# Routing steps in other slots of the attention bodies, and scatters two by two

**Profiler page.** How to read it: one execution, slowest core, us unless ns; L and a number is a source line. 1 busy time by engine, 2 the same in 40 slices (tenths; PEclk the granted TensorE clock), 3 DMA queues, 4 the chain that set the end, 5 groups by cost and what they waited for, 6 DMA issues and landing times. The chain is left out here.

```text
span 1446.3 us, 41628 instructions
## 1 busy us (share of the span) xinstructions
PE 1355.4 (94%) x13880; PEld 972.9 (67%) x13880; DVE 1036.1 (72%) x2553; ACT 932.6 (64%) x1940; POOL 483.7 (33%) x655
## 2 busy tenths in 40 slices
PE   2999999999999999999999968999999999999996
PEld 1466666666666666666665646777877778877784
DVE  4688889899898898998898875665556654344442
ACT  5677878787877878788787765566656553333331
POOL 4423233424424324234333033333344332222221
PEclk9999999999999999999999968999999999999999
DMA  4010101101111101102010235333376753122461
GB/s 118 27 41 26 42 26 45 45 27 54 38 41 39 51 26 52 41 29 64 26 41 21 102 100 166 95 98 97 98 206 173 232 156 89 31 32 34 118 202 16
DMA packets 54866, 107.16 MB, mean 74 GB/s; under 512 B 10832, under 2 KB 32720, under 8 KB 54672
## 3 DMA queue, kind: packets, MB, share of 16 engines
q0 software_dynamic: 23712, 55.71, 15.1%
q1 hardware_dynamic: 30112, 47.75, 10.5%
q10 hardware_dynamic: 848, 1.07, 0.3%
HBM read 69.16 MB, written 35.34 MB: 72 GB/s over the span
## 5 line engine op out<-in xcount | busy, mean ns | idle before, releaser
L872 ACT ACTIVATE sg<-gP,consts 128x512 f32<-128x512 f32 x126 | 86.4, 686 | 241.1 <-PE uP L1434 241.1
L1351 DVE SCALAR_TENSOR_TENSOR act_h<-uP,consts,sg 128x512 f32<-128x512 f32 x126 | 94.6, 751 | 204.0 <-ACT sg L872 203.3
L1434 PE MATMUL fP<-zTs,ws 128*128 128x112 f16 (+1 forms) x1536 | 221.1, 294 | 8.0 <-DVE zTs L1318 5.3
L730 ACT ACTIVATE pr<-ms,nmax 112x488 f32<-112x488 f32 x256 | 179.0, 699 | 15.8 <-DVE nmax L984 14.2
L1434 PE MATMUL fP<-ws,zTs 128*128 128x512 f16 x768 | 186.8, 379 | 0.5 <-DVE kT L974 0.2
L984 DVE CUSTOM_DVE_ANT_0 ms<-simP,madd,sim_undo 112x488 f32<-112x488 f32 x256 | 184.1, 719 | 2.7 <-PE simP L1482 0.8
L1434 PEld LDWEIGHTS fP<-zTs,ws 128*128 128x128 f16 x1536 | 109.8, 99 | 99.8 <-issue 37.0
L1434 PE MATMUL yP<-W,aT 128*128 (+1 forms) x1512 | 175.4, 273 | 1.6 <-DVE aT L1357 1.5
L990 DVE SCALAR_TENSOR_TENSOR pT<-ptP,pT 122x448 f16<-122x448 f32 x256 | 157.9, 617 | 20.9 <-ACT pT L737 19.9
L1434 PEld LDWEIGHTS yP<-W,aT 128*128 128x128 f16 x1512 | 147.6, 98 | 32.7 <-issue 3.3
L737 ACT ACTIVATE pT<-ptP 122x448 f16<-122x448 f32 x256 | 137.8, 538 | 39.8 <-PE ptP L1492 38.7
(11 more groups left out here) (220 smaller groups left out, 2517.3 us busy)
## 6 DMA issues: line engine op xcount, KB each, us to landing
raw<-wffn POOLq DMA_DIRECT2D x36, 512.0 KB, 6.1
split_experts<-W POOLq DMA_DIRECT2D x12, 1024.0 KB, 8.8
W<-split_experts SPq DMA_DIRECT2D x16, 768.0 KB, 8.6
xc<-ctxt SPq DMA_DIRECT2D x32, 375.0 KB
xt<-routed_rows POOLq DMA_DIRECT2D x63, 129.0 KB, 2.4
raw<-wffn SPq DMA_DIRECT2D x12, 512.0 KB, 8.2
xl<-x SPq DMA_DIRECT2D x32, 112.0 KB
xres<-x SPq DMA_DIRECT2D x32, 112.0 KB, 4.5
```

The costliest lines, as they stand in the source:

```text
L730: nc.scalar.activation(pr[h % 2][:, :], ms[h % 2][:, :], ACT.Exp, bias=nmax[p][:, h:h + 1], scale=-1.0, accum_out=rsum[p][:, h:h + 1]).the ...
L872: nc.scalar.activation(sg[i][:, :], gP[i][:, :], ACT.Silu, scale=constant(place, 0)).then_inc(s_silu, 1)
L1351: nc.vector.scalar_tensor_tensor(out=act_h[i][:, :], in0=uP[i][:, :], scalar=constant(place, 2), in1=sg[i][:, :], op0=ALU.mult, op1=ALU.mu ...
L1434: last = nc.tensor.matmul(o, lhs(k, a), rhs(k, c), start=n == 0, stop=n == len(todo) - 1)
```

**Timings so far.**

| | before |
|---|---|
| median of 3 runs | 1447.31 us (1446.4 to 1447.69) |
| profiled execution, its time / its span | 1447.89 / 1446.3 us |
| TensorE matmul busy (PE) | 1355.4 us, 94% |
| VectorE busy (DVE) | 1036.1 us, 72% |
| ScalarE busy (ACT) | 932.6 us, 64% |
| GpSimd busy (POOL) | 483.7 us, 33% |
| granted TensorE clock, mean | 0.985 |

**Computes.**

```python
def reference(x, ctx_1024, mask_BxS2_bk0, g_xattn, g_ffn, ...):
    # _L0_xattn_ref(ctx, latents, mask, ...), 8 heads of 64, queries from the latents
        x = layernorm(x, gamma_media, beta_media)
        latents = layernorm(latents, gamma_lat, beta_lat)
        kv = jnp.concatenate((x, latents * kv_gate), axis=1)
        q = (latents @ Wq).reshape(b, n, HEADS, DIM_HEAD)
        k = (kv @ Wk).reshape(b, f + n, HEADS, DIM_HEAD)
        v = (kv @ Wv).reshape(b, f + n, HEADS, DIM_HEAD)
        sim = jnp.einsum('bqhd,bkhd->bhqk', q * SCALE, k)
        sim = jnp.where(valid_full[:, None, None, :], sim, NEG_INF)
        attn = jax.nn.softmax(sim, axis=-1)
        out = jnp.einsum('bhqk,bkhd->bqhd', attn, v).reshape(b, n, HEADS * DIM_HEAD)
        return out @ Wout
    # _L0_ffn_ref(hidden_states, ...), 8 experts of 1024, two for each token
        confidences = jax.nn.sigmoid(jnp.einsum('bsh,eh->bse', x, conf_w) + conf_b)
        bids = confidences * wealth
        top_bids, selected_experts = jax.lax.top_k(bids, K)
        routing_weights = jax.nn.softmax(top_bids, axis=-1)
        combine = jnp.sum(jax.nn.one_hot(selected_experts, E) * routing_weights[..., None], axis=2)
        # each expert: (silu(x @ gate) * (x @ up)) @ down
        output = jnp.einsum('ebsh,bse->bsh', expert_out, combine)
    x = x + jnp.tanh(g_xattn[0]) * _L0_xattn_ref(ctx_1024, _layernorm(x), mask_BxS2_bk0, ...)
    x = x + jnp.tanh(g_ffn[0]) * _L0_ffn_ref(_layernorm(x), ...)
    return x
```

**Change tried.** The routing steps move: none at head two or three of the bodies g = 1 and 2 any more, instead heads six, seven and the next head zero, and in g = 3 heads zero, two and four to seven. The place steps (17 to 19) were at head five and six of g = 3 and are at six and seven. The last quad has a table of its own. The expert ordering of body 28, once at heads two, four, five and six, is at heads zero, six and seven of body 28 and head zero of body 29. The scatters were four in a body, at the end of g = 3 and of the next g = 0; they are now two at the end of each body, with one semaphore for each sequence of the quad instead of one for two, and the waits on them follow.

```diff
--- before.py
+++ after.py
@@ -72,15 +72,15 @@
 QUADS = B // 4
 RCHAIN = 20
 
-QUAD_AT = {(1, 2): (1, 1, 0), (1, 4): (0, 1, 0), (1, 5): (0, 0, 2), (1, 6): (1, 0, 0), (1, 7): (1, 0, 0),
-           (2, 2): (1, 1, 0), (2, 4): (0, 1, 0), (2, 5): (0, 0, 2), (2, 6): (1, 0, 0), (2, 7): (1, 0, 0),
-           (3, 2): (1, 1, 0), (3, 4): (0, 1, 0), (3, 5): (0, 0, 2), (3, 6): (1, 0, 0)}
+QUAD_AT = {(1, 6): (0, 0, 2), (1, 7): (1, 1, 1),
+           (2, 0): (0, 1, 1), (2, 6): (0, 0, 2), (2, 7): (1, 1, 1),
+           (3, 0): (0, 1, 1), (3, 2): (1, 0, 0), (3, 4): (1, 0, 0), (3, 5): (0, 0, 1), (3, 6): (0, 0, 1), (3, 7): (1, 1, 0)}
 ECHAIN = 6
 SPLIT_SQ = {(B - 1, h): (h,) for h in range(PIECES)}
 SPLIT_AT = {(B - 1, 7): (0, 1), (B, 0): (2,), (B, 1): (3,), (B, 2): (4,), (B, 6): (5,)}
-ORDER_AT = {2: (0, 1, 2), 4: (3, 4, 5), 5: (6, 7, 8), 6: (9, 10, 11)}
-LAST_QUAD_AT = {(3, 2): (1, 1, 0), (3, 3): (2, 0, 0), (3, 4): (1, 1, 0)}
-QUAD_STEPS = {1: 0, 2: 7, 3: 14}
+ORDER_AT = {(B - 4, 0): (0, 1), (B - 4, 6): (2, 3, 4), (B - 4, 7): (5, 6, 7), (B - 3, 0): (8, 9, 10, 11)}
+LAST_QUAD_AT = {(3, 0): (0, 1, 1), (3, 2): (1, 0, 0), (3, 3): (0, 0, 1), (3, 4): (2, 1, 1)}
+QUAD_STEPS = {1: 0, 2: 5, 3: 12}
 PAIR_AT = {(B - 1, 5): (0, 1, 2, 3), (B - 1, 6): (4, 5, 6, 7, 8), (B - 1, 7): (9, 10, 11, 12, 13),
            (B, 3): (15, 16), (B, 4): (17, 18, 19),
            (B + 1, 2): (0, 1, 2, 3, 4), (B + 1, 3): (5, 6, 7, 8, 9), (B + 1, 4): (10, 11, 12, 13),
@@ -287,7 +287,7 @@
 
         s_rexp, s_route, s_oh, s_gexp, s_rank, s_slots, s_zcopy = [sem(n) for n in (
             "s_rexp", "s_route", "s_oh", "s_gexp", "s_rank", "s_slots", "s_zcopy")]
-        s_scat = [sem(f"s_scat{i}") for i in range(2)]
+        s_scat = [sem(f"s_scat{i}") for i in range(4)]
 
         s_raw = [sem(f"s_raw{i}") for i in range(PIECES)]
         s_rawp = [sem(f"s_rawp{i}") for i in range(PIECES)]
@@ -532,11 +532,11 @@
                 pool.dma_start(raw[:, piece_cols(c)],
                               wffn[bass.ds(e, 1), :, piece_cols(c)].rearrange("a p c -> (a p) c")).then_inc(s_rawp[c], 16)
 
-            def scatter(n, half):
+            def scatter(n, g):
 
                 pool.wait_ge(s_slots, n + 1)
-                pool.wait_ge(s_zcopy, n * 4 + (half * 2 + 2))
-                scatter_rows(half)
+                pool.wait_ge(s_zcopy, n * 4 + g + 1)
+                scatter_rows(g)
 
             def scatter_pair(n, half):
 
@@ -547,15 +547,15 @@
                     pool.wait_ge(s_padw, 16 * E)
                     for t in range(AHEAD):
                         pool.wait_ge(s_xt[t], 16)
-                scatter_rows(half)
-
-            def scatter_rows(half):
+                for g in (half * 2, half * 2 + 1):
+                    scatter_rows(g)
+
+            def scatter_rows(g):
 
                 apart(pool)
-                for g in (half * 2, half * 2 + 1):
-                    for c in range(2):
-                        pool.indirect_dma_start(xs[:, :], bass.IndirectOffsetOnAxis(ap=slot_i[:, c, g:g + 1], axis=0),
-                                                zrow[:, g, c, :], None).then_inc(s_scat[half], 16)
+                for c in range(2):
+                    pool.indirect_dma_start(xs[:, :], bass.IndirectOffsetOnAxis(ap=slot_i[:, c, g:g + 1], axis=0),
+                                            zrow[:, g, c, :], None).then_inc(s_scat[g], 16)
 
             def load_count(b, p, step):
 
@@ -579,12 +579,14 @@
                     rstd(b + 3)
                 if b == B - 1:
                     scatter(q - 1, 0)
+                    scatter(q - 1, 1)
                 if b == B:
 
-                    scatter(QUADS - 2, 1)
+                    scatter(QUADS - 2, 2)
+                    scatter(QUADS - 2, 3)
                     pool.wait_ge(s_order, 1)
-                    pool.wait_ge(s_scat[0], 64 * (QUADS - 2))
-                    pool.wait_ge(s_scat[1], 64 * (QUADS - 2))
+                    for i in range(4):
+                        pool.wait_ge(s_scat[i], 32 * (QUADS - 2))
                     for t in range(AHEAD):
                         load_tile(t, t)
                 if holds(b, 1, B):
@@ -597,8 +599,8 @@
                     scatter_pair(QUADS, 1)
                 if quad and b < B - 1:
                     scatter(q - 1, 0)
-                if g == 0 and holds(b, 8, B - 1):
-                    scatter(q - 2, 1)
+                if g < 3 and holds(b, 8, B - 1):
+                    scatter(q - 2, g + 1)
 
             rstd(0)
 
@@ -645,8 +647,8 @@
                         put_pieces(done, FREE_AT[j])
 
             pool.wait_ge(s_tab, 1)
-            pool.wait_ge(s_scat[0], 64 * QUADS)
-            pool.wait_ge(s_scat[1], 64 * QUADS)
+            for i in range(4):
+                pool.wait_ge(s_scat[i], 32 * QUADS)
             pool.wait_ge(s_pad0, 32)
 
             pool.wait_ge(s_x1st[0], 16 * PAIRS)
@@ -747,7 +749,7 @@
             def copy_rows(b, g, n):
 
                 act.wait_ge(s_z2, b + 1)
-                need(act, s_scat[g // 2], n * 64)
+                need(act, s_scat[g], n * 32)
                 nc.scalar.activation(zrow[:, g, 0, 0:D], z2[g][:, :], ACT.Copy)
                 nc.scalar.activation(zrow[:, g, 1, 0:D], z2[g][:, :], ACT.Copy).then_inc(s_zcopy, 1)
 
@@ -1109,9 +1111,8 @@
                 width = rows.stop - rows.start
                 if step == 17:
 
-                    for half in range(2):
-                        if rows.start <= half * 2 < rows.stop:
-                            need(dve, s_scat[half], (QUADS - 1 if rows.stop - rows.start == 2 else n) * 64)
+                    for g in range(rows.start, rows.stop):
+                        need(dve, s_scat[g], (QUADS - 1 if rows.stop - rows.start == 2 else n) * 32)
                     nc.vector.tensor_scalar(zrow[:, rows, 0, D + 1:D + 2], w1[:, rows].unsqueeze(2), gates[0:S, 1:2], None, ALU.mult)
                     nc.vector.scalar_tensor_tensor(out=zrow[:, rows, 1, D + 1:D + 2], in0=w1[:, rows].unsqueeze(2), scalar=gates[0:S, 1:2],
                                                    in1=gexp[:, rows].unsqueeze(2), op0=ALU.mult, op1=ALU.mult)
@@ -1257,8 +1258,8 @@
                         probs_lo(b - 1, H - 2 + h)
                     if h >= 2 and holds(b, 0, B - 1):
                         probs_lo(b, h - 2)
-                    if isinstance(b, int) and b == B - 4 and h in ORDER_AT:
-                        for step in ORDER_AT[h]:
+                    if (b, h) in ORDER_AT:
+                        for step in ORDER_AT[(b, h)]:
                             order_experts(step)
                     if isinstance(b, int) and (b, h) == (B - 1, 6):
                         expert_bound(0, fP[0])
```

**Forecast.** The prediction took TensorE to set the time of the attention bodies. It summed 13.0 us of stalls plus 1.0 for the ordering less 1.8 for crowding, about 12 us, to 1435.2 us, range 1431.5 to 1442.5 us.

**Effect.** New time over old: 0.9983, so close to no change.

| | before | after |
|---|---|---|
| median of 40 runs | 1447.76 us | 1445.26 us |
| lowest to highest | 1445.80 to 1450.52 | 1442.86 to 1447.40 |
| span of the profiled execution | 1446.3 us | 1444.1 us |

The ratio after / before is 0.9983, with a 95% interval of 0.9978 to 0.9988: 2.5 us faster, where 12 us were forecast, and outside the range given.

What follows compares the result with a forecast made beforehand.

Steps and rivals of the forecast that it cites:

- TensorE sets the time of a body: Attention bodies: TensorE busy 24.30 of 24.77 us, with seven routing steps or none, so routing is free unless TensorE waits.
- Two steps stalled beside GpSimd's subtraction: Two bodies of each four: bids update 1.61 us against 0.17, weight step 1.47 against 0.15; the change moves both away.
- The stall: Two bodies of each four, 1.02 and 1.14 us over the free one: twelve stalls at 1.08 us, 13.0 us gained.
- The seven steps between head six and the next head zero: VectorE hardly idle there: some 2 us of steps, 0.3 us lost in each of six quads, 1.8 us in all.
- Spreading the scatters: Body g = 0: four scatter transfers do not lengthen it, 24.77 us too, so spreading them is worth about nothing.
- The expert ordering, done once in body 28: That body lasts 27.05 us, 2.28 over the free one; with its steps elsewhere it may give back 1 us.
- The strongest counter-case: Moved steps stall on GpSimd's other work, crowded heads add 0.3 us to twelve bodies: 1451 us; slower by over 0.2%: 0.06.

**Why the prediction was too large a gain.**

A body is the work of one sequence, eight heads; four bodies, g = 0 to 3, make a quad, and VectorE does 20 short routing steps in g = 1 to 3. pT are the split probabilities and the maximum is that of the scores; TensorE needs both from VectorE. Six quads repeat alike. The change was forecast to take off 12 us and took off 2.5. The main cause: it removed two stalls worth 1.78 us in a quad, but put five steps at head six, where VectorE has no idle time, and these cost 1.23 us in a quad.

**TensorE sets the time of a body: right.** In the kernel before, a body in which it waits only 0.2 us lasts 24.77 us, with routing steps in it or without. With only two steps moved, all three routing bodies but the ranks' own matmuls are back at that length.

**Two steps stalled beside GpSimd's subtraction, and the change frees them: right, and shown.** The two are the bids update (which takes the first chosen expert out of the bids) and the weight step (a sum for the routing weights). Moved by two heads in the kernel before, with nothing else changed, the bids update takes 0.19 us instead of 1.61 and the weight step 0.17 instead of 1.47, and the time falls from 1446.79 to 1437.76 us. The Trainium skill, "SBUF — State Buffer", section "Who interferes with whom", has such a mechanism: VectorE in a two-port mode and GpSimd contend for one pair of ports, and an operation of VectorE with both inputs in SBUF contends with GpSimd's reads; the one that comes second blocks fully. The traces agree for both steps (the weight step is a tensor_scalar, the bids update has two inputs in SBUF): beside the 2.46 us subtraction, which started first, they last until its end. That the weight step runs in a two-port mode is not shown by a trace. A third step, the sum of the two choices (`both`, two inputs in SBUF), agrees only in part: it took 0.51 us instead of 0.18 beside GpSimd's 1.19 us mask instruction, but ended some 0.65 us before that instruction did (a profile's ends on GpSimd are rough). It stayed as slow when the other two were moved, and the quad took 99.46 us, against 99.47 in a kernel where it took 0.18 us; so this stall cost nothing. The reciprocal, which ran beside the subtraction at 480.66 us, took 0.34 us there and 0.35 us elsewhere.

**The stall was put at 13.0 us, twelve of 1.08 us: somewhat too much.** The prediction charged g = 3's whole excess over the free body's 24.77 us, 1.14 us, to the stall. But 0.38 us of it are eight matmuls that TensorE does for the ranks, once in a quad, wherever VectorE's steps stand. The stall is the difference between the quad before and the one with the two steps moved, 101.24 - 99.46 = 1.78 us, in six quads 10.7 us. The median time fell by 9.0 us, with an interval of 6.2 to 11.0.

**The seven steps between head six and the next head zero were put at a loss of 1.8 us: the step that failed.** They cost 100.70 - 99.47 = 1.23 us in each quad, 7.4 us in six. This is the main cause of the small gain, and the run that isolates it is the changed kernel with five steps of each quad at head five instead of head six: it took 1437.74 us, where the kernel before took 1446.79 beside it; the change took 1445.26, where the kernel before took 1447.76. That is 6.6 us more gained by the medians, 7.4 by the quads. The prediction took a thin loss of 0.3 us a quad, spread from head six to head zero. In fact the loss sits in one place: the steps behind the norm at head six push back the pT and the maximum right behind them. TensorE takes both at once, since its next instructions are the product with that pT and the scores that need that maximum, and VectorE has no idle time there to take the steps up. So 0.48, 0.33 and 0.47 us of steps in the three bodies became 0.42, 0.33 and 0.47 us of TensorE's time. One head earlier VectorE waits 0.8 us for ScalarE in a free body, and the same steps vanish in that wait. The trace of the kernel before had both facts: 0.80 us of idle time ahead of pT at head five, and none ahead of it at head six. They were not read slot by slot.

**Is it the spot, or the number of steps between head six and head zero? Mostly the spot.** With the five steps at head seven instead, as many in that stretch, the kernel took 1442.9 us and a quad 100.24 us, 0.46 less than the change but 0.78 more than with no loss. TensorE now loses its time at head seven: 0.15 us ahead of its product with pT and 0.29 us ahead of its transposes in g = 1. That these wait for a bank of PSUM which VectorE's step for qT, behind the routing steps, empties late is read from the order in the program and not shown. So what counts is each spot's own slack: the steps fit at head five, some of them at head seven, and none at head six.

**Spreading the scatters was worth nothing: right.** With the scatters and semaphores of the change alone the kernel took 1446.96 us beside 1446.79, ratio 1.0006 (0.9996 to 1.0015).

**The expert ordering, done once in body 28, gives back 1 us when moved: wrong, it gives nothing.** Body 28 fell from 27.05 to 26.36 us, of which the scatters alone may be 0.29 us (26.76 us with only them changed). But two ordering steps now stand ahead of VectorE's addition at head one, from which a body is measured, and lengthen the window before it, which lasts 26.10 us where the other bodies g = 3 last 25.54. Bodies 29 to 31, with the last quad's new table, are 0.13, 0.93 and 0.22 us longer, and the window behind them is 0.41 us shorter (12.75 against 13.16). All this together costs 0.7 us. The two kernels whose quads are equal (99.47 and 99.46 us: the five steps at head five, and the kernel before with two steps moved) have the new and the old tables outside their quads, and end at 1437.74 and 1437.76 us. Why body 30 grew was not traced.

**The sum by the runs:** 10.7 us of stall removed, 7.4 us lost at head six, leaves 3.3 us in six quads (their measured difference is 6 x 0.54 = 3.2 us); less 0.7 us for the ordering and the last quad, that is 2.5 us. The span is 2.2 us shorter and the median 2.5 us.

**The strongest counter-case, 1451 us with the stalls moved along: did not happen.** That was the rival in which the moved steps meet GpSimd's other work. Neither of the two long steps stalls in its new place; the bids update at head six has a median of 0.193 us, the weight step at head four 0.165.

**What to carry to other kernels.**

When small steps are woven into an engine that is nearly full, ask of each slot how long that engine is idle there and who takes the next result: here a slot with idle time took the steps for nothing, and one without passed them on nearly whole, since the critical engine was next in line. A single step of four elements a partition took 1.3 us more when it ran beside a 2.46 us GpSimd instruction, so find such steps first by their longest duration against their shortest; moving those two alone took off 9.0 us, the whole change 2.5. And subtract the critical engine's own extra work before its longer body is called a stall.

**What was not expected of the hardware.**

The weight step works on 4 elements in each of 112 partitions, and still lasted 1.47 us beside GpSimd's subtraction against 0.165 us away from it. Indirect transfers that GpSimd issued did not have this effect on the one step looked at: the normalisation (z, 112x256, all in SBUF) took 0.41 us while GpSimd's scatter instruction of 1.05 us ran beside it, and 0.40 us without one. In the profile of the changed kernel, at head six of g = 1, shown waits of 0.16 and 0.21 us stood for 0.33 and 0.09 us of lost time, so that here only the distances between starts added up to the body's growth.
